# Attention on one core: tile numbers read ahead of the waits on three engines, and layer 2's mask made on ScalarE

**Trace summary.** The page is one execution under the profiler, slowest core; times in us unless marked ns, Lnnn a source line. Parts: engine busy times, 40 slices in busy tenths (PEclk is TensorE's granted clock), DMA queues, the critical chain, the costliest instruction groups (busy, mean ns, idle before and its releaser), DMA issues. The chain is left out here.

```text
span 3856.2 us, 94985 instructions
## 1 busy us (share of the span) xinstructions
PE 3389.4 (88%) x25656; PEld 2889.7 (75%) x25864; DVE 3171.6 (82%) x10839; ACT 2110.8 (55%) x8723; POOL 2125.2 (55%) x1946
## 2 busy tenths in 40 slices
PE   5799999999947799999999999996277999999990
PEld 2577777777723799999999999996256888889880
DVE  6577777777777698999899998987776999999987
ACT  0233333333313688888888887886334555666650
POOL 3344444444333787777777777773465444444443
PEclk8899999999979899999999999998698999999995
DMA  6644444444402787888888787874102333333331
GB/s 167 197 133 131 133 133 131 133 132 131 128 34 109 165 172 162 165 160 164 161 161 165 159 165 155 164 157 85 54 20 73 105 106 106 109 108 112 107 91 37
DMA packets 269903, 489.85 MB, mean 127 GB/s; under 512 B 73054, under 2 KB 119866, under 8 KB 269408
## 3 DMA queue, kind: packets, MB, share of 16 engines
q0 software_dynamic: 147008, 383.36, 43.2%
q1 hardware_dynamic: 114854, 90.80, 8.3%
q10 hardware_dynamic: 7546, 9.86, 0.8%
HBM read 451.82 MB, written 32.04 MB: 125 GB/s over the span
## 5 line engine op out<-in xcount | busy, mean ns | idle before, releaser
L1261 POOL DMA_INDIRECT t_xl<-d_xl,idx x832 | 802.7, 965 | 613.1 <-PE banks L1315 436.8
L1315 PE MATMUL banks<-t_xl,t_exps_t 128*128 128x128 f32 (+1 forms) x4160 | 760.0, 314 | 43.7 <-ACT t_exps_t L1348 39.5
L1285 PE MATMUL banks<-t_leaky,att_col 128*128 128x128 f32 x4992 | 720.7, 281 | 11.1 <-issue 0.2
L1342 ACT ACTIVATE t_exps<-banks,t_low 128x128 f32<-128x128 f32 x2080 | 724.9, 356 | 0.3
L1268 POOL DMA_INDIRECT t_xl<-d_xr,idx x416 | 644.1, 1548 | 129.1 <-issue 126.4
L657 POOL DMA_INDIRECT g_xw<-d_xw,idx x416 | 393.6, 946 | 570.3 <-DVE g_z L730 403.8
L1285 PEld LDWEIGHTS banks<-t_leaky,att_col 128*128 128x128 f32 x4992 | 661.8, 192 | 20.9
L1377 DVE SCALAR_TENSOR_TENSOR acc<-acc,t_fade,banks 128x128 f32 (+1 forms) x2080 | 663.1, 368 | 1.7 <-issue 0.7
L1315 PEld LDWEIGHTS banks<-t_xl,t_exps_t 128*128 128x128 f32 x4160 | 529.2, 191 | 114.1 <-ACT t_exps_t L1348 89.8
L1299 PE MATMUL banks<-ident,t_xl 128*128 128x128 f32 x2496 | 560.8, 278 | 34.8 <-DMA t_xl<-d_xr,idx 23.0
L1334 ACT ACTIVATE t_slope<-banks 128x512 f32<-128x512 f32 (+1 forms) x832 | 408.3, 491 | 243.6 <-PE banks L1305 220.8
(11 more groups left out here) (191 smaller groups left out, 5821.7 us busy)
## 6 DMA issues: line engine op xcount, KB each, us to landing
t_dlb<-d_dl SPq DMA_DIRECT2D x104, 256.0 KB
g_eat<-in_ea64t SPq DMA_DIRECT2D x416, 32.0 KB, 2.1
t_xl<-d_xl,idx POOLq DMA_INDIRECT x832, 4.3
t_ea<-d_ea SPq DMA_DIRECT2D x208, 36.0 KB
d_xw<-s_xws SPq DMA_DIRECT2D x26, 256.0 KB, 4.6
g_xw<-d_xw,idx POOLq DMA_INDIRECT x416
d_xl<-p_xls SPq DMA_DIRECT2D x26, 256.0 KB
d_xr<-p_xr SPq DMA_DIRECT2D x26, 256.0 KB, 2.2
```

Source lines behind the costliest of these rows:

```text
L1261: nc.gpsimd.indirect_dma_start(out=xl[:, i.slot(RING)], out_offset=None, in_=k[f"d_xl{layer}"], in_offset=at).then_inc(xl_in[i.slot(RING)] ...
L1285: last = nc.tensor.matmul(o, w["att_col"][:, c:c + 1].to_broadcast((P, P)), leaky[:, j.slot(4), c * P:(c + 1) * P], start=False, stop=(c = ...
L1315: last = nc.tensor.matmul(sum_ps[:, j.slot(2), cols], exps_t[:, j.slot(2), h * P:(h + 1) * P], xl[:, j.slot(RING), cols], start=True, stop ...
L1342: last = nc.scalar.activation(exps[:, j.slot(2), cols], wide_ps[:, j.slot(2), cols], ACT.Exp, bias=low[:, j.slot(2), h:h + 1], accum_out=s ...
```

**Timings so far.**

- median of 3 runs: 3859.54 us (3858.41 to 3864.72)
- profiled execution, its own time: 3858.01 us
- its span: 3856.2 us
- TensorE busy: 3389.4 us, 88%
- VectorE busy: 3171.6 us, 82%
- ScalarE busy: 2110.8 us, 55%
- GpSimd busy: 2125.2 us, 55%
- attention steps, layer 1: about 1269 to 2658 us of the span
- attention steps, layer 2: about 2941 to 3752 us of the span

**Reference program.**

```python
m = xl[src] + xr[dst] + e
score = jnp.sum(jax.nn.leaky_relu(m, NEG_SLOPE) * att, -1)
smax = jax.ops.segment_max(score, dst, num_segments=N)
ex = jnp.exp(score - smax[dst])
denom = jax.ops.segment_sum(ex, dst, num_segments=N)
alpha = ex / (denom[dst] + 1e-16)
out = jax.ops.segment_sum(alpha[:, :, None] * xl[src], dst, num_segments=N)
```

**Modification.**

1. On TensorE (layer 2 only), ScalarE and VectorE (both layers) `tiles.of` is called at an earlier place: on TensorE at the top of the turn, ahead of the wait for `leaky`; on ScalarE at the top, ahead of the wait for the messages; on VectorE ahead of the wait for the scores.
2. In layer 2 `cold` is made by ScalarE, behind `slope` and ahead of `low`, as the absolute difference of the two numbers (0 for a match, a positive number otherwise). ScalarE gets a wait for the scores of four steps ago, and TensorE a wait for `cold_made`.
3. In layer 1 `cold` stays on VectorE, with one operation (not equal: 1, else 0). The diagonal of `bigi` becomes negative.

```diff
-                nc.gpsimd.affine_select(out=k["bigi"][:], in_=k["bigi"][:], compare_op=ALU.not_equal, fill=BIG,
+                nc.gpsimd.affine_select(out=k["bigi"][:], in_=k["bigi"][:], compare_op=ALU.not_equal, fill=-BIG,
...
+        cold_made = sem(n + "cold_made", own)
...
                 def body(i):
+                    if layer == 2 and i.live:
+                        tiles.of(i.s)
                     j = i.back(2)
                     if j.live:
                         pe.wait_ge(leaky_made, j.done)
+                        if layer == 2:
+                            pe.wait_ge(cold_made, j.done)
...
                 def body(i):
+                    if i.back(2).live:
+                        tiles.of(i.back(2).s)
                     if i.live:
                         act.wait_ge(m_made, i.done)
                         nc.scalar.activation(slope[:, i.slot(2)], m_ps[:, i.slot(2), 0:W], ACT.Copy, scale=SLOPE).then_inc(slope_made, 1)
+                    if layer == 2 and i.live:
+                        if i.back(4).live:
+                            act.wait_ge(wide_made, i.back(4).done)
+                        nc.scalar.activation(cold[:, i.slot(4)], k["node_row"][:], ACT.Abs, scale=-1.0,
+                                             bias=k["dl"][:, i.s:i.s + 1]).then_inc(cold_made, 1)
...
                     if j.live:
+                        tiles.of(j.s)
                         dve.wait_ge(wide_made, j.done)
                         nc.vector.tensor_reduce(top[:, j.slot(2)], wide_ps[:, j.slot(2), 0:HP].rearrange("p (h e) -> p h e", e=P),
                                                 AX.X, ALU.max).then_inc(top_made, 1)
-                    if i.live:
+                    if layer == 1 and i.live:
                         nc.vector.tensor_scalar(cold[:, i.slot(4)], k["node_row"][:], k["dl"][:, i.s:i.s + 1],
-                                                -1.0, ALU.is_equal, ALU.add)
+                                                None, ALU.not_equal)
```

**Estimate beforehand.** Layer 1 was taken as bound by a chain through TensorE, VectorE and ScalarE, layer 2 by VectorE. Savings of 60 and 40 us made 100, 94 kept: 3858.0 - 94 = 3764 us, range 3738 to 3808.

**Outcome.** The kernel now needs 2.9% less time.

The changed kernel takes 3747.99 us (median of 4 runs, 3745.78 to 3752.85) against 3859.51 (4 runs) before: ratio 0.971, 95% interval 0.9693 to 0.9727. That is faster, as forecast; the predicted 3764 was 16 us too high, inside its range of 3738 to 3808. The profiled execution took 3749.01, 109.0 less than that of before (3858.0).

What follows compares the result with a forecast made beforehand.

Steps and rivals of the forecast that it cites:

- Layer 1's pace: Layer 1's quiet step falls from 3.276 to 3.18 us through a shorter chain, saving 40 us over 414 steps.
- TensorE's floor: TensorE's step when its sum does not wait: 3.17 us in layer 1, 1.82 in layer 2; late next in both.
- Layer 2's pace: Layer 2's quiet step falls from 1.892 us to TensorE's 1.82, saving 30 us over 415 steps.
- VectorE's floor: Layer 2: VectorE's step becomes 1.76 us, a .44 gap from maximum to t_low plus 1.32 for the rest.
- ScalarE's numbers: ScalarE's tile number ahead of its wait: t_fade's end to low falls from .26 to .12 us, saving .14 or .07.
- Cold on ScalarE: Layer 2's cold costs ScalarE .30 us ahead of low, with .10 open; VectorE gains at most some .05.
- The rival of 3788: ScalarE becomes late in layer 2: cold costs .50 us, the step stays at 1.89; 3788 us, chance .12.
- The loads: VectorE's and ScalarE's packed-number loads stop waiting for each other; 20 us back in layer 1, 10 in layer 2.
- a reserve for late transfers: Of 100 us summed, 94 were kept, as TensorE would have no slack to cover single late transfers.
- TensorE's own stream: Rival: layer 2's shift, mask, load and extra wait on TensorE lie open, .29 us a step; 3879 us, chance .05.
- loads alone: Rival: register work moves and nothing else follows, only the loads' 30 us are saved; 3828 us, chance .06.
- the gathers: Rival: GpSimd's two gathers a step pace layer 1 at 3.26 us; 67 us saved, 3791 us, chance .08.

Runs made afterwards that it cites:

- cold twice: Changed kernel with ScalarE making layer 2's cold twice, the first time into a spare buffer nobody reads: 3774.93 us, ratio 0.978 to the kernel before.
- cold only: Kernel before with layer 2's cold moved to ScalarE and every tile number behind its wait as before: 3861.02 us, ratio 0.9997.
- loads only: Kernel before with only the load of packed numbers moved ahead of the waits on VectorE and ScalarE: 3823.75 us, ratio 0.9902.

**Why the prediction held, and where it missed.**

- **Layer 1's pace**: forecast 3.18, measured 3.169; 415 x (3.276 - 3.169) = 44 us, forecast 40. The step from maximum to `t_low` is .84 (.85), and `t_low` does overlap `cold`. TensorE's floor is late next, shown by the run without the mask product.
- **Layer 2's pace**: forecast 1.82, measured 1.825; 28 us, forecast 30. The gap is .43 (.44), and VectorE's floor of 1.76 showed as soon as TensorE had less to do (1.755).
- **ScalarE's numbers**: `low` starts .12 behind `t_fade`, as forecast, where .26 stood; this is read with `cold` back on VectorE. In the changed kernel's layer 2 `low` follows `cold`, and its .13 is no sign of it.
- **Cold on ScalarE, right in price by luck**: "I take .30" was set between two durations, .19 and .348, and the duration of `cold` is .392, above both. The sum was not hurt, because the next instruction starts .29 behind it: the duration overlaps its neighbour, and .29 is what the chain pays. "ScalarE: Activation LUTs" of the Trainium skill, section What ACT_TABLE_LOAD costs, gives the estimate of .39 worked out in the prediction, and the trace agrees with it as a duration. The prediction took that .39 for the price and saw no margin; with cold twice, .22 of margin was found. The same page of the Trainium skill, section Rules for kernel authors, has VectorE for simple arithmetic; the durations agree, .28 on VectorE with `cold` back and .39 on ScalarE. The rival of 3788 did not come: the move bought nothing, and cost nothing that can be measured.
- **The loads, right in sum and wrong in division**: forecast 20 and 10 us, measured 22 and 10. "They no longer wait for each other" holds. But "about half of 1.1" for each was wrong: ScalarE's load ahead is worth 17 of layer 1's 32 us alone, VectorE's 3. What is left of a group was forecast at .6: in layer 1 it is .3 to 1.6, in the mean .9; in layer 2 it is .50 around 3111, and TensorE's own load, which no term held apart, costs .65 more.
- **What the 15 us of the profiled runs are** (3764 against 3749.0): 5 from the stages (104.9 against 100), 6 from a reserve for late transfers that were not needed, 5 between the stages, less 1 elsewhere. The 5 between the stages were in no term, and no run explains them: that stretch was 280.4 in the kernel before, 278.2 with cold only, 278.5 with the loads only, and 274.4 to 278.1 in the others.
- **The rivals**: TensorE's own stream fell with the number put back; loads alone is what 3823.75 measured, forecast 3828; the gathers set layer 1 only once TensorE has less to do.

**What to carry to other kernels.**

A register operation behind a semaphore wait is part of the chain, and no busy share shows it: look for idle time on an engine that is put down to its own last instruction, and move whatever doesn't depend on the wait ahead of it. Before crediting such an edit with more than the next engine allows, read that engine's step where it didn't wait: here TensorE's 1.82 and 3.17, seen in single steps of the kernel before, gave the new pace within .5%. Where a change has parts, cost each by itself: one of the three moved numbers and the mask's new engine were worth nothing.

**What was not expected of the hardware.**

- A ScalarE operation over 128x128 shows .392 us in the trace and holds up the next by .29 to .30; VectorE's `cold` in layer 1 shows .39 where its successor starts .23 behind it. Durations in a timeline are not prices: starts are.
- A load of packed numbers took from 1.01 to 1.95 us. In layer 1 of the kernel before ScalarE's, the second to start, had a median of 1.81 and VectorE's 1.10. In the changed kernel VectorE's, now the second by .2 to .6 us, had the long one:

```profile
L148 ACTq TENSOR_LOAD <-packs x7: 1025/1115/1640, 1273.8 to 2499.7; - x7
L148 DVEq TENSOR_LOAD <-packs x7: 1097/1635/1951, 1274.5 to 2500.3; - x7
```

  In layer 2 the second is no longer than the first (1.02 and 1.10 in the earlier trace rows), so the order alone doesn't decide it, and no run tells what does.
- With the mask product gone, the same loads cost layer 1 nothing that shows, though no load was touched: what is paced by gathers has room for them.
